# Self attention's probabilities and values in float32, low halves of expert weights behind semaphores, another order of events, and 25 unread products of the keys

**Profile.** How to read it: one execution, slowest core, us unless ns; L and a number is a source line. 1 busy time by engine, 2 the same in 40 slices (tenths; PEclk the granted TensorE clock), 3 DMA queues, 4 the chain that set the end, 5 groups by cost and what they waited for, 6 DMA issues and landing times. The chain is left out here.

```text
span 411.2 us, 7681 instructions; the slowest of 8 cores (408.3 to 411.2 us)
## 1 busy us (share of the span) xinstructions
PE 329.6 (80%) x2827; PEld 263.5 (64%) x2827; DVE 243.4 (59%) x535; ACT 202.3 (49%) x462; POOL 166.0 (40%) x101
## 2 busy tenths in 40 slices
PE   0989885892999999999994789667378358699996
PEld 0544663752989898988882467446336337599996
DVE  3487755448636352524413689655855735888963
ACT  2376652222566565656633678626435214546531
POOL 2000142100966564656890768532500502454600
PEclk9999999565799999999997599969858656899999
DMA  5599301940259999999962140400040220044000
GB/s 144 167 338 289 113 2 10 291 166 1 101 132 272 272 301 279 296 315 298 296 227 71 34 155 2 153 2 2 4 150 2 77 76 2 0 155 155 2 2 22
DMA packets 37036, 55.25 MB, mean 134 GB/s; under 512 B 2666, under 2 KB 27656, under 8 KB 36872
## 3 DMA queue, kind: packets, MB, share of 16 engines
q1 hardware_dynamic: 36472, 54.53, 44.3%
q10 hardware_dynamic: 528, 0.24, 0.2%
HBM read 53.38 MB, written 0.23 MB: 130 GB/s over the span
## 5 line engine op out<-in xcount | busy, mean ns | idle before, releaser
L775 POOL TENSOR_TENSOR w_first<-w_staged,w_first 128x1024 f16<-128x1024 f32 x32 | 70.2, 2215 | 65.9 <-ACT w_first L766 65.9
L1363 POOL TENSOR_TENSOR m_split<-w_staged,m_split 128x1024 f16<-128x1024 f32 x24 | 51.7, 2166 | 29.3 <-ACT m_split L1356 29.2
L1293 PE MATMUL ex_yb<-w_second,ex_h 128*128 128x256 f32 x256 | 59.2, 384 | 0.3 <-DVE ex_yf L1184 0.2
L1293 PEld LDWEIGHTS ex_yb<-w_second,ex_h 128*128 128x128 f32 x256 | 47.4, 190 | 6.3 <-issue 0.5
L1281 PE MATMUL ex_hid<-ex_xT,w_first 128*128 128x128 f16 x768 | 48.0, 225 | 1.2 <-ACT ex_xT L1225 0.8
L1281 PEld LDWEIGHTS ex_hid<-ex_xT,w_first 128*128 128x128 f16 x768 | 45.4, 101 | 4.0 <-issue 3.3
L1238 ACT ACTIVATE ex_h<-ex_hid,b 128x128 f32<-128x128 f32 x128 | 36.2, 370 | 13.9 <-PE ex_hid L1281 13.9
L1189 DVE SCALAR_TENSOR_TENSOR ex_y<-ex_yf,ex_slot_gate,ex_y 128x256 f16<-128x256 f32 x16 | 28.6, 1788 | 9.3 <-ACT ex_y L1252 9.3
L2138 PE MATMUL ex_z<-hT,m_split 128*128 128x224 f16 x192 | 25.4, 271 | 3.8 <-DVE ex_p L2064 3.8
L766 DVE CAST w_first<-w_staged 128x1024 f16<-128x1024 f32 x15 | 12.6, 843 | 24.5 <-DMA w_staged<-in_w 24.5
L2069 DVE TENSOR_TENSOR ex_split<-ex_p,ex_split 128x224 f16<-128x224 f32 x32 | 26.7, 834 | 0.2 <-ACT ex_split L2111 0.2
(11 more groups left out here) (353 smaller groups left out, 691.9 us busy)
## 6 DMA issues: line engine op xcount, KB each, us to landing
w_staged<-in_w SPq DMA_DIRECT2D x16, 1024.0 KB, 15.9
w_second<-in_w SPq DMA_DIRECT2D x16, 1024.0 KB, 14.4
w_staged<-in_m_w SPq DMA_DIRECT2D x24, 512.0 KB, 6.0
b<-in_b SPq DMA_DIRECT2D x1, 2048.0 KB, 11.5
xa_wl<-in_w0l SPq DMA_DIRECT2D x1, 768.0 KB, 13.0
k<-khi SPq DMA_DIRECT2D x16, 46.9 KB, 6.4
ctx<-in_ctx SPq DMA_DIRECT2D x2, 281.2 KB
rows<-in_rows SPq DMA_DIRECT2D x1, 544.5 KB, 17.4
```

Of the source, the lines that this page charges most:

```text
L775: eng.tensor_tensor(core.w_first[:, e % RING, 1, at], core.w_staged[:, e % STAGES, at], core.w_first[:, e % RING, 0, at], ALU.subtract).th ...
L1293: last = pe.matmul(yb[0:SLOTS, 0:D], h[:, e % 2, f, :], core.w_second[:, e % RING, f * D:(f + 1) * D], start=(f == 0), stop=(f == FC - 1))
L1363: eng.tensor_tensor(core.m_split[e][:, 1, n, :], core.m_staged[:, e % M_STAGED, n, :], core.m_split[e][:, 0, n, :], ALU.subtract).then_inc ...
```

**Timings so far.**

| | before |
|---|---|
| time, median of 3 | 413.63 us (413.29 to 427.57) |
| the profiled execution's own time | 413.06 us |
| its span on the slowest core | 411.2 us (all cores 408.3 to 411.2) |
| mean granted TensorE clock, dies 0 and 1 | 0.873, 0.871 |
| PE busy | 329.6 us, 80% |
| PEld busy | 263.5 us, 64% |
| DVE busy | 243.4 us, 59% |
| ACT busy | 202.3 us, 49% |
| POOL busy | 166.0 us, 40% |

**Computes.**

```python
def _L1_xattn_ref(query, key, value, Wq, bq, Wk, bk, Wv, bv, Wo, bo):
    q = (query @ Wq + bq).reshape(B, Nq, NUM_HEADS, HEAD_DIM).transpose(0, 2, 1, 3)    # 16 heads of 16
    k = (key @ Wk + bk).reshape(B, Nk, NUM_HEADS, HEAD_DIM).transpose(0, 2, 1, 3)
    v = (value @ Wv + bv).reshape(B, Nk, NUM_HEADS, HEAD_DIM).transpose(0, 2, 1, 3)
    attn = jax.nn.softmax(jnp.einsum('bhqd,bhkd->bhqk', q, k) * SCALE, axis=-1)
    out = jnp.einsum('bhqk,bhkd->bqhd', attn, v).reshape(B, Nq, QUERY_DIM)
    return out @ Wo + bo

def attention(x, wq, wk, wv, wo, freqs_cis):                        # self attention of _L1_ffn_ref
    q, k, v = ((x @ w).reshape(B, S, NH, HD) for w in (wq, wk, wv))  # 16 heads of 16
    q, k = apply_rope(q, freqs_cis), apply_rope(k, freqs_cis)
    scores = jnp.einsum('bqhd,bkhd->bhqk', q, k) / np.sqrt(HD)
    scores = jnp.where(causal[None, None], scores, NEG)
    attn = jax.nn.softmax(scores, axis=-1)
    return jnp.einsum('bhqk,bkhd->bqhd', attn, v).reshape(B, S, H) @ wo

def moe_ffn(x, router_w, w1, w2, w3):                               # 8 experts, 2 chosen, 256 -> 512 -> 256
    probs = jax.nn.softmax(x @ router_w, axis=-1)
    topv, topi = jax.lax.top_k(probs, TOPK)
    ...
    ye = jnp.einsum('eti,eih->eth', jax.nn.silu(h1) * h3, w2)
    return jnp.einsum('te,eth->th', combine, ye)

def _L1_ffn_ref(x, ...):
    h = x + attention(rmsnorm(x, attn_norm_w), wq, wk, wv, wo, freqs_cis)
    return h + moe_ffn(rmsnorm(h, ffn_norm_w), router_w, w1, w2, w3)

x = x + tanh(g_xattn[0]) * _L0_xattn_ref(ctx_768, layernorm(x), ...)
x = x + tanh(g_ffn[0]) * _L0_ffn_ref(layernorm(x), ...)             # 16 experts, 256 -> 1024 -> 256
x = x + tanh(g_xattn[1]) * _L1_xattn_ref(layernorm(x), ctx_768, ctx_768, ...)
x = x + tanh(g_ffn[1]) * _L1_ffn_ref(layernorm(x), ...)
```

**Patch.**

- Self attention's probabilities (`spT`) stay in float32 and are multiplied with float32 values `sv`; the events `shigh` (a ScalarE copy to float16) and `slow` (a VectorE subtraction) go, and `sout` divides both halves of the heads at once, without the sum of two parts.
- The normalisation ahead of self attention computes both powers in one GpSimd step (`sln`), and `xn` straight from `x`.
- Low halves of expert weights: 9 instead of 12 pieces in the merged stage, at other events, two of the places with a wait of GpSimd for VectorE; in the last stage GpSimd begins only after 21 steps of the choice of experts.
- The order of self attention's events is another. The zeroing of `q1` and `q2` is spread over the first layer's expert stage, the zeroing of `sv` goes.
- 25 products of the keys `k1` with an identity are written to a bank and read by nobody.

```diff
-M_LOADS = {"ex0": (0, M_STAGED), "at": (M_STAGED, 6), "ex1": (6, E1)}
-M_PIECES = {"at": range(0, 3 * 4), "ex1": range(3 * 4, 3 * E1)}
+M_LOADS = {"ex0": (0, M_STAGED), "at": (M_STAGED, 5), "ex1": (5, E1)}
+M_PIECES = {"at": range(0, 3 * 3), "ex1": range(3 * 3, 3 * E1)}
...
+CHOICE_STEPS = 21
+ARRAYS_AFTER = [13, 17, 21, 25]
...
-                for q in (core.q1, core.q2):
-                    pool.memset(q[:], 0.0)
+                    if j in ARRAYS_AFTER:
+                        pool.memset((core.q1, core.q2)[ARRAYS_AFTER.index(j) // B][:, ARRAYS_AFTER.index(j) % B, :, :], 0.0)
...
-            (5, 0): [("chT", 0, 0), ("chT", 0, 1)], (5, 1): [("cwo", 0, 0), ("cwo", 0, 1), ("turns", 0, 0)],
-            (5, 2): [("sln1", 0, 0)], (6, 0): [("sln2", 0, 0)], (6, 2): [("sx", 0, 0)], (6, 3): [("cnorm", 1, 0), ("sqk", 0, 0)],
-            (7, 0): [("sturn", 0, 0)], (7, 2): [("shalf", 0, 0)],
-            (7, 3): [("chT", 1, 0), ("sq1T", 0, 0), ("skT", 0, 0), ("sv", 0, 0)],
-            (8, 0): [("smax", 0, 0), ("sq1T", 0, 1), ("skT", 0, 1)],
-            (8, 2): [("sq2T", 0, 0), ("smax", 0, 1), ("sq1T", 0, 2)], (8, 3): [("cnorm", 1, 1)]}
+            (5, 0): [("chT", 0, 0), ("chT", 0, 1)], (5, 1): [("cwo", 0, 0), ("cwo", 0, 1)], (5, 2): [("sln", 0, 0), ("turns", 0, 0)],
+            (6, 1): [("sxr", 0, 0)], (6, 3): [("sx", 0, 0), ("cnorm", 1, 0)], (7, 1): [("sqk", 0, 0)],
+            (7, 3): [("sturn", 0, 0), ("chT", 1, 0)],
+            (8, 2): [("shalf", 0, 0)],
+            (8, 3): [("sq1T", 0, 0), ("skT", 0, 0), ("cnorm", 1, 1), ("smax", 0, 0), ("skT", 0, 1), ("sq1T", 0, 1),
+                     ("chT", 1, 1), ("cwo", 1, 0), ("cwo", 1, 1), ("sln", 1, 0), ("smax", 0, 1), ("sv", 0, 0), ("sq2T", 0, 0),
+                     ("sq1T", 0, 2)]}
...
-    fill = {0: [("chT", 1, 1), ("cwo", 1, 0), ("cwo", 1, 1), ("sln1", 1, 0)], 1: [("sln2", 1, 0)],
-            2: [("sx", 1, 0), ("sout", 0, 0)], 3: [("sqk", 1, 0)]}
+    fill = {0: [("sxr", 1, 0)], 1: [("sx", 1, 0)], 2: [("sqk", 1, 0)]}
     for c in range(H1 // HG):
-        order += first(c - 1, "slow") + first(c, "sst") + first(c + 2, "smax") + first(c + 1, "sq2T") + first(c, "shigh")
-        order += first(c - 1, "spv") + first(c + 3, "sq1T") + fill.get(c, [])
-    order += [("slow", 0, 3), ("sturn", 1, 0), ("spv", 0, 3), ("shalf", 1, 0), ("sout", 0, 1), ("sq1T", 1, 0), ("skT", 1, 0),
-              ("shT", 0, 0), ("smax", 1, 0), ("sv", 1, 0), ("sq1T", 1, 1), ("skT", 1, 1), ("shT", 0, 1), ("smax", 1, 1),
-              ("sq2T", 1, 0), ("sq1T", 1, 2)]
-    fill = {0: [("swo", 0, 0), ("swo", 0, 1)], 1: [("shn", 0, 0)], 2: [("sout", 1, 0), ("srouter", 0, 0)],
-            3: [("shT", 1, 0)], 4: [("sout", 1, 1), ("shT", 1, 1), ("swo", 1, 0), ("swo", 1, 1), ("shn", 1, 0), ("srouter", 1, 0)]}
+        order += first(c, "sst") + first(c + 2, "smax") + first(c + 1, "sq2T") + first(c - 1, "spv") + first(c + 3, "sq1T")
+        order += fill.get(c, [])
+    order += [("sturn", 1, 0), ("spv", 0, 3), ("shalf", 1, 0), ("sout", 0, 0), ("sq1T", 1, 0), ("skT", 1, 0), ("shT", 0, 0),
...
+              ("smax", 1, 0), ("skT", 1, 1), ("sq1T", 1, 1), ("sv", 1, 0), ("smax", 1, 1), ("sq2T", 1, 0), ("sq1T", 1, 2)]
...
-M_HIGHS_AFTER = {("cx", 1, 0): 4, ("chigh", 0, 5): 1, ("chigh", 0, 11): 1, ("chigh", 1, 5): 1, ("shigh", 0, 0): 1,
-                 ("shigh", 0, 1): 1, ("shigh", 0, 2): 1, ("shigh", 1, 0): 1, ("shigh", 1, 1): 1}
-M_LOWS_AFTER = {("cq1T", 0, 0): 4, ("clow", 0, 4): 1, ("clow", 0, 10): 1, ("clow", 1, 4): 1, ("sx", 1, 0): 2, ("shn", 0, 0): 3}
+M_HIGHS_AFTER = {("cx", 1, 0): 5, ("chigh", 0, 5): 1, ("chigh", 0, 11): 1, ("sq2T", 0, 1): 1, ("sq2T", 0, 2): 1}
+M_LOWS_AFTER = {("cq1T", 0, 0): 4, ("clow", 0, 4): 1, ("clow", 0, 10): 1, ("sxr", 1, 0): 1, ("sturn", 1, 0): 2}
+CLOCK_BEFORE = {("cx", 0, 0): 10, ("cq", 0, 0): 3, ("cq1T", 0, 0): 9, ("cmax", 0, 0): 3}
...
-        kk, sv = st.sb("kk", [S, B, 2, H1 * PAD], F16), st.sb("sv", [S, B, H1, 2 * VW], F16)
+        kk, sv = st.sb("kk", [S, B, 2, H1 * PAD], F16), st.sb("sv", [S, B, H1, VW])
...
-        spT = st.sb("spT", [S, 2, W])
-        sph, spl = (st.sb(n, [S, 2, W], F16) for n in ("sph", "spl"))
+        spT = st.sb("spT", [S, 4, W])
...
-                    if what == "sln1":
-                        pool.wait_ge(s_var, 2 * b + 1)
-                        pool.tensor_tensor(srstd[:, b:b + 1], sve[:, b:b + 1], core.half[0:S, 0:1], ALU.pow).then_inc(s_rstd, 1)
-                    if what == "sln2":
-                        pool.wait_ge(s_var, 2 * b + 2)
-                        pool.tensor_tensor(srms[:, b:b + 1], sms[:, b:b + 1], core.half[0:S, 0:1], ALU.pow).then_inc(s_rstd, 1)
+                    if what == "sln":
+                        pool.wait_ge(s_var, b + 1)
+                        pool.tensor_tensor(spower[:, b, :], spower[:, b, :], core.half[0:S, 0:2], ALU.pow).then_inc(s_power, 1)
+                    if what == "sxr" and b == B - 1:
+                        pool.wait_ge(xr_ready, b + 1)
+                    if what == "sturn" and b == B - 1:
+                        pool.wait_ge(sq2_ready, b + 1)
...
+                    if what == "sln":
 
                         dve.wait_ge(sums_ready, b + 1)
                         dve.bn_aggr(smoments[:, b, :], core.x_sums[:, b, :]).then_inc(s_stats, 1)
+                        dve.wait_ge(s_stats, b + 1)
+                        var = smoments[:, b, 1:2]
+                        dve.tensor_scalar(spower[:, b, 0:1], var, LN_EPS, None, ALU.add)
+                        dve.tensor_scalar(spower[:, b, 1:2], var, 1.0 + RMS_EPS, LN_EPS * RMS_EPS, ALU.mult, ALU.add)\
+                           .then_inc(s_var, 1)
+                    if what == "sxr":
+
+                        dve.wait_ge(s_power, b + 1)
+                        dve.tensor_scalar(xn[:, b, :], core.x[:, b, :], smoments[:, b, 0:1], spower[:, b, 1:2],
+                                          ALU.subtract, ALU.mult).then_inc(xr_ready, 1)
+                        dve.tensor_scalar(core.base[:, b, :], core.x[:, b, :], smoments[:, b, 0:1], spower[:, b, 0:1],
                                           ALU.subtract, ALU.mult).then_inc(n_ready, 1)
...
-                    if what == "slow":
-
-                        n = at("slow", b, j)
-                        dve.wait_ge(sph_ready, n)
-                        after(dve, spv_written, n - 2)
-                        dve.tensor_tensor(spl[:, n % 2, :], spT[:, n % 2, :], sph[:, n % 2, :], ALU.subtract).then_inc(spl_ready, 1)
                     if what == "sout":
 
-                        n, hs = at("sout", b, j), slice(j * H1 // 2, (j + 1) * H1 // 2)
-                        o = bank_of("spv", b, 2 * j)[0:S, 0:H1 // 2 * 2 * VW].rearrange("p (h d) -> p h d", d=2 * VW)
-                        dve.wait_ge(spv_written, at("spv", b, 2 * j + 1))
-                        dve.reciprocal(rtotal[:, b, hs], o[:, :, HD1]).then_inc(out_step, 1)
-                        dve.tensor_copy(both[:, b, hs, :], o[:, :, 0:HD1]).then_inc(out_step, 1)
-                        dve.wait_ge(out_step, 2 * n)
-                        dve.tensor_tensor(both[:, b, hs, :], both[:, b, hs, :], o[:, :, VW:VW + HD1], ALU.add)\
-                           .then_inc(out_read, 1)
-                        dve.wait_ge(out_read, n)
-                        dve.tensor_tensor(by_head(heads[:, b, :])[:, hs, :], both[:, b, hs, :], widen(rtotal[:, b, hs], 2, HD1),
-                                          ALU.mult).then_inc(sheads_ready, 1)
+                        n = at("sout", b)
+                        o = bank_of("spv", b)[0:S, 0:H1 * VW].rearrange("p (h d) -> p h d", d=VW)
+                        dve.wait_ge(spv_written, at("spv", b, NC - 1))
+                        dve.reciprocal(rtotal[:, b, :], o[:, :, HD1]).then_inc(out_step, 1)
+                        dve.wait_ge(out_step, n)
+                        dve.tensor_tensor(by_head(heads[:, b, :]), o[:, :, 0:HD1], widen(rtotal[:, b, :], 2, HD1), ALU.mult)\
+                           .then_inc(sheads_ready, 1)
...
-                        after(act, spl_ready, n - 2)
-                        act.activation(spT[:, n % 2, :], bank_of("sst", b, j)[0:S, 0:W], ACT.Exp, scale=HD1 ** -0.5)\
+                        after(act, spv_written, n - 4)
+                        act.activation(spT[:, n % 4, :], bank_of("sst", b, j)[0:S, 0:W], ACT.Exp, scale=HD1 ** -0.5)\
                            .then_inc(sprobs_ready, 1)
-                    if what == "shigh":
-                        n = at("shigh", b, j)
-                        act.wait_ge(sprobs_ready, n)
-                        after(act, spv_written, n - 2)
-                        act.activation(sph[:, n % 2, :], spT[:, n % 2, :], ACT.Copy).then_inc(sph_ready, 1)
...
+                    if (what, b, j) in CLOCK_BEFORE:
+                        for n in range(CLOCK_BEFORE[what, b, j]):
+                            pe.matmul(banks["score"][1][:, 0:C], core.identh[:], k1[:, n % B, n % NC, :], start=True, stop=True)
...
```

(56 more changed lines are left out.)

30 lines of the change are left out of this document (8 added, 22 removed).

**Effect.** Run time went down by 5.1%.

| | before | after |
|---|---|---|
| time, median of 4 | 413.59 us | 392.9 us |
| ratio to before, 95% interval | | 0.9491 [0.9471, 0.9512] |
| span of the slowest core | 411.2 us | 391.0 us |
| mean granted clock, dies 0 and 1 | 0.873, 0.871 | 0.906, 0.906 |
| PE, DVE, ACT, POOL busy | 329.6, 243.4, 202.3, 166.0 us | 328.5, 241.8, 197.0, 164.0 us |

The ratio compares undisturbed runs alone: in some runs part of the cores shows a lower clock (one took 400.8 us), and these are left out.

A forecast was written before the change was run, and what follows sets the result against it. The prediction took a chain across TensorE, VectorE and ScalarE to set the merged attention stage's length, with no engine full. Its terms, 10 + 4 + 3 + 2 + 1 - 3 = 17 us, took 413.6 to 396.5 us, range 388 to 404.

The forecast's parts named there:

- The standstills, 10 us: Merged attention stage: two VectorE operations beside GpSimd's subtractions, 5.13 and 6.33 us, fall to 0.62 each; about 10 us gained.
- The float32 probabilities, 2 us: Self attention: a ScalarE copy and VectorE subtraction leave each of eight groups, mostly hidden; 2 us gained at exposed ends.
- The clock, 4 us on top: Shorter waits keep TensorE's clock up: 3 us off matmuls at half clock in the merged stage, 1 in choosing experts.
- The choice of experts, 3 us: Choice of experts: the gate on GpSimd removes most of the 3.8 us that TensorE waits; 3 us gained.
- The 25 products, 1 us of gain: Where the clock is 0.50 over 13 us: cost what they return, or gain 2 if they raise it; 1 us counted.
- The costs, 3 us: Three losses of 1 us each: gated low half, late low halves in the expert stage, packed self attention preparation.
- A late low half ahead of an expert's products near the end: Expert stage: of three more low halves there, the last is barely ahead of its products; 1 us lost.
- The gated low half: Merged attention stage: one low half behind a VectorE semaphore still meets the normalisation behind it; 1 us lost.
- The tighter packing of self attention's preparation: Merged attention stage: self attention's preparation is packed behind cross attention; 1 us lost.

**Why the prediction was right in its direction and its size, and wrong in several of its terms.**

The forecast was 396.5 us, in a range of 388 to 404; 392.9 us were measured. It counted 17 us of gain (413.6 less 17 is 396.6), the ratio of 0.9491 makes 21.

**The main cause.** TensorE waits less in the merged attention stage, where no engine is full: its idle time there falls from 39.0 to 19.9 us, and the stage from 119.6 to 99.6. TensorE's busy time hardly changes (80.6 and 79.7 us, the second with 25 unread products in it). Two parts of the change matter most. The low halves of the expert weights no longer run beside the VectorE operations that TensorE waits for in self attention: the kernel before with their new treatment alone took 403.5 us (ratio 0.9770, 9.5 us less than before), and the changed kernel with their old treatment put back took 405.9 us (0.9822 against 0.9491, 13.7 us more). The remaining 11.5 us, from 0.9770 to 0.9491, belong to the float32 probabilities, the new order, the shorter normalisation, the single division and the 25 products together. The float32 probabilities take a ScalarE copy and a VectorE subtraction out of each of eight groups: with only these two steps put back, 0.57 and 0.62 us each, the changed kernel took 406.4 us (13.9 us more), and 402.9 us (10.2 us more) where the subtraction was kept clear of GpSimd. So the changed kernel needs them gone. How much they would give in the kernel before, with its order, no run shows; nor was the order undone alone.

**The standstills, 10 us: right.** Two VectorE operations took 5.13 and 6.33 us beside GpSimd's subtractions, and the forecast counted 4.5 + 5.7 us. (It took 0.62 us as the plain length of both; the normalisation takes 0.35, which makes 6.0 of its 5.7.) The low halves alone gave 9.5 us, all of it as less waiting of TensorE. With the old treatment back, the normalisation took 6.37 us beside GpSimd's 6.29. The Trainium skill, page "SBUF — State Buffer", section "SBUF: two separate sides", says that VectorE and GpSimd share a pair of ports as an exclusive lock: for a VectorE operation with two SBUF inputs or in a two-port mode, whichever of the two engines starts first holds it for its whole instruction, and the other is blocked. This case agrees in which operations are held: operations that read SBUF alone took 1.2 to 6.4 us beside GpSimd, while divisions and copies that read PSUM kept their 0.38 to 0.43 us. It differs in one point: the normalisation lasted through three GpSimd instructions in a row, not one.

**Meetings that the forecast did not see.** In the first part of the merged stage two low halves of the changed kernel still hold a VectorE subtraction of cross attention, for 2.44 and 2.59 us instead of 0.62; TensorE's waits for these subtractions rise from 0.9 to 4.8 us. Against that, its wait for the normalised tokens of the first batch element was 4.8 us before, 2.7 with the low halves alone changed, and none after the whole change, which computes both powers in one step. Neither had a term in the forecast.

**The float32 probabilities, 2 us: mis-sized.** The forecast held the copy and the subtraction to be hidden except at the ends. With only the low halves changed TensorE still waited 5.5 us for them, and in the changed kernel not at all. Put back into the changed kernel without a meeting with GpSimd, they cost 10.2 us. That number is not the price of the two steps alone: as put back, the first two copies stood behind a 1.05 us ScalarE copy of expert weights that was not there in the kernel before, and the first wait of TensorE, 1.06 us, is about that long. Behind this wait the clock falls to 0.50, and the product for queries and keys takes 3.73 us instead of 1.95. Of the 10.4 us by which the merged stage is longer in that kernel's trace, 5.7 are TensorE busy for longer with the same work and 4.7 are waits. With the meeting it is 10.0 and 4.2 of 14.2 us, at a mean clock of 0.54 over 290 to 305 us, where the changed kernel had 0.89. That the slower clock is what makes TensorE busy for longer is read from these rows; no run held the clock and left the steps in. A cost went unpriced as well: a group's product of probabilities and values takes 0.92 us in float32, where the float16 one before took 0.56, both at full clock; by estimate, eight times this difference is some 3 us.

**The clock, 4 us on top: not separable.** Without the 25 products TensorE is busy for 78.0 us in the merged stage, 2.6 less than before, and that is net of the slower float32 products. But the low halves alone left its busy time where it was (80.8 us), and its mean clock too (0.76 before, 0.75 with them), so no quicker clock came with the standstills' end as the forecast had it. Where a wait is put back into the changed kernel, the clock does add to it: with the old low halves the first part of the stage has one wait of 2.92 us instead of 0.98, half clock over the 5 us from 270 us on, and is 6.4 us longer, 5.2 of them TensorE's busy time. That may also be why the parts do not add up: undoing the low halves costs 13.7 us and undoing the two steps 13.9, more together than the 21 us of the whole change. The stage's mean clock is 0.79 and 0.77 in these two kernels, 0.86 in the changed one.

**The choice of experts, 3 us: wrong.** GpSimd's wait for the choice was to remove most of TensorE's 3.8 us there. TensorE waited 3.5 us after the change. The small steps of the choice ran undisturbed, but the low halves then came three in a row and held the next operation, the update of the tokens, for 2.71 us instead of 0.75. Without the wait the kernel took 392.9 us, ratio 0.9514 [0.9494, 0.9533] against 0.9491 [0.9471, 0.9512]: no difference that these runs can show.

**The 25 products, 1 us of gain: not had.** They brought the clock to 1.00 by 228 us instead of 237, and yet the stage was 99.6 us with them and 98.3 without (on core 0 98.1 and 98.3), and the ratios (0.9491 with, 0.9476 without) have overlapping intervals. The first products begin at half clock and run past the moment at which the first transpose could start: it began 1.80 us after VectorE's normalisation started, 0.47 us in the kernel before. The quicker clock did not last either: TensorE had little to do, and it fell to 0.54 over 240 to 243 us.

**The costs, 3 us.** A late low half ahead of an expert's products near the end made TensorE wait 0.7 us, and the last stage is 0.8 us longer in all; 1 us had been counted. The gated low half costs nothing in the changed kernel, since it starts as the normalisation behind its semaphore is already under way; it costs 3.7 us where the probability subtraction is put back. The tighter packing of self attention's preparation shows no cost: the first part of the stage is 3.7 us shorter. What the forecast did not price is there too: with the low halves as before, this part took 69.9 us instead of 63.5, as one low half stood ahead of the powers for self attention.

So 10 us of the forecast were measured as forecast; 3 for the choice and 1 for the products were not there, and the probabilities, the order and the normalisation made up for more than both. That the sum came within 4 us of the measured time is in part luck.

**What to carry to other kernels.**

In a stage where no engine is full, look first at what TensorE waits for: here 19 of the 20 us came off its idle time. A wait put into a tight stage can cost more than its length, since the clock can fall behind it: here one wait that grew by 1.9 us went with 6.4 us of loss. Look for VectorE operations far above the shortest of their shape and for the GpSimd instruction beside each; move that instruction to a stretch where VectorE reads PSUM, and check what it meets there, as a semaphore alone may only choose another victim. When a step is put back for a test, check what now stands ahead of it in its engine's queue. Parts that each can bring the clock down do not add up, so measure both one alone and all but one.

**What the runs showed of the hardware.**

- The granted clock fell to 0.50 behind a short wait: TensorE waited 1.06 us (busy 0.94 of 2 us in 288 to 290 us), the clock averaged 0.82 over the next 2 us and was 0.50 over 292 to 298 us, though TensorE was busy in all of those 6 us.
- A clock that was raised early fell again: from 1.00 over 228 to 240 us to 0.54 over 240 to 243 us, after TensorE was busy for 1.35 of 3 us. The Trainium skill, page "TensorE: Matmul & The Clock Gate", section "What's actually happening", says that the clock has only two levels, 1.2 and 2.4 GHz; the rows of these traces agree, with 0.50 and 1.00 in every stretch in which the clock does not change.
- A VectorE operation can stand still through several GpSimd instructions in a row (6.33 us beside three of 2.1 us each) or through one of them only (2.71, 1.89 and 1.79 us beside another three). What decides between the two stays open.
- A product of four heads' probabilities and values took TensorE 0.92 us in float32 (17 columns, eight recorded instructions) and 0.56 us as two float16 halves (34 columns, eight recorded instructions), both at a granted clock of 1.00.
